# Linear attention with adaLN and a routed feed-forward on one core: state kept as a running sum in SBUF, a second PSUM bank for denominators, key rows and v, h2's norm moved on ScalarE, and a first block that loads x in one stretch

## What was changed

- TensorE writes each tile's state product, alone, into the half of the bank pN that the spread denominators have just left. DVE adds it to S_sum in SBUF, and makes S from S_sum with the mask after it has multiplied the numerators; the bank pSt is given up.
- In its place stands a second bank, pR, that takes the denominators, the key rows and v. x^T, q and k stay in pQ. The waits follow: k_rows no longer waits for q, v no longer for k's elu, k no longer for the copy of the key rows.
- The denominators' matmuls stand ahead of q's projection, no longer behind the logits, and DVE's work on them (max, reciprocal, widening) ahead of q's sum, no longer at the step's end.
- ScalarE makes h2's norm (norm2) right behind the score copy, no longer at the end of the step.
- First block: the columns of wmod that h's shift and scale need are loaded first; x is loaded in one stretch; ScalarE issues the store of the modulation rows and the load of ga, and the wait for ga is GpSimd's in the attention block; statistics of two batches of x are made in the block, no longer of four, and those of the other six in the steps of batch 0 (6 tiles a step, no longer 4).

```diff
--- before.py
+++ after.py
@@ -160,8 +160,11 @@
     mean1, rstd1 = sb("mean1", [P, NT + 4, 2]), sb("rstd1", [P, NT + 4])
     shift1 = sb("shift1", [P, NT + 4])
     stats1 = sb("stats1", [P, TB, 6])
-    work1, bits1 = sb("work1", [P, NT // 2 + 4]), sb("bits1", [P, NT // 2 + 4], I32)
-    x_in, stat_done, mv_done = [sem(f"x_in{n}") for n in range(B // 2 + 1)], sem("stat_done"), sem("mv_done")
+    EARLY = 2
+    work1, bits1 = sb("work1", [P, NT - EARLY * TB + 4]), sb("bits1", [P, NT - EARLY * TB + 4], I32)
+    x_in = [sem(f"x_in{n}") for n in range(EARLY + (B - EARLY) // 2)]
+    stat_done, mv_done = sem("stat_done"), sem("mv_done")
+    bc_in = sem("bc_in")
     newton1, norm1_ready = sem("newton1"), sem("norm1_ready")
 
     def moments(dve, ts):
@@ -199,24 +202,18 @@
         pT = tmp.enter_context(nc.psum_tensor("pT", [P, 4, B], F32))
         small_in, wq_in = sem("small_in"), sem("wq_in")
         silu_done, mod_done, modT_done = sem("silu_done"), sem("mod_done"), sem("modT_done")
-        ga_parts, mod_ready, mod_out, bc_in = sem("ga_parts"), sem("mod_ready"), sem("mod_out"), sem("bc_in")
+        ga_parts, mod_ready, mod_out, wmod_in = sem("ga_parts"), sem("mod_ready"), sem("mod_out"), sem("wmod_in")
         made, hi_done, zeroed = sem("masks_made"), sem("hi_done"), sem("zeroed")
         with nc.Block() as block:
             @block.sync
             def _(sp):
                 sp.dma_start(cT[:, :, :], c_d).then_inc(small_in, 16)
-                sp.dma_start(wmod[:, :, :], wmod_d).then_inc(small_in, 16)
+                sp.dma_start(wmod[:, :, 0:2 * E], wmod_d[:, :, 0:2 * E]).then_inc(small_in, 16)
                 sp.dma_start(gate[:, :, :], gate_d).then_inc(small_in, 16)
-                for n in range(B // 2):
-                    sp.dma_start(X1[:, n * TB:(n + 1) * TB, :], x_t[:, n * TB:(n + 1) * TB, :]).then_inc(x_in[n], 16)
-                sp.wait_ge(mod_ready, 3)
-                sp.dma_start(mod_d, mrow[:, :, :]).then_inc(mod_out, 16)
-                sp.wait_ge(mod_out, 16)
-                sp.dma_start(ga[:, :, :], mod_d[:, GA, :].rearrange("(o b) e -> o b e", o=1).broadcast_to([P, B, E])).then_inc(bc_in, 16)
-                for n in range(B // 2, B):
-                    sp.dma_start(X1[:, n * TB:(n + 1) * TB, :], x_t[:, n * TB:(n + 1) * TB, :]).then_inc(x_in[B // 2], 16)
-                sp.wait_ge(bc_in, 16)
-                sp.wait_ge(small_in, 48)
+                for n in range(B):
+                    sp.dma_start(X1[:, n * TB:(n + 1) * TB, :], x_t[:, n * TB:(n + 1) * TB, :]).then_inc(x_in[n if n < EARLY else (n + EARLY) // 2], 16)
+                    if n == 0:
+                        sp.dma_start(wmod[:, :, 2 * E:6 * E], wmod_d[:, :, 2 * E:6 * E]).then_inc(wmod_in, 16)
 
             @block.scalar
             def _(act):
@@ -226,22 +223,27 @@
                 act.activation(sT[:, :, :], cT[:, :, :], ACT.Silu).then_inc(silu_done, 1)
                 act.wait_ge(wq_in, 32)
                 act.activation(wq_hi[:, :, :], wq_raw[:, :, :], ACT.Copy).then_inc(hi_done, 1)
+                act.wait_ge(mod_ready, 3)
+                act.dma_start(mod_d, mrow[:, :, :]).then_inc(mod_out, 16)
+                act.wait_ge(mod_out, 16)
+                act.dma_start(ga[:, :, :], mod_d[:, GA, :].rearrange("(o b) e -> o b e", o=1).broadcast_to([P, B, E])).then_inc(bc_in, 16)
 
             @block.tensor
             def _(pe):
                 pe.wait_ge(small_in, 48)
                 pe.wait_ge(silu_done, 1)
-                for n in range(3):
-                    for c in range(EC):
-                        mm = pe.matmul(pm[0:B, n, :], sT[:, c, :], wmod[:, c, 512 * n:512 * n + 512],
-                                       start=c == 0, stop=c == EC - 1)
-                mm.then_inc(mod_done, 1)
-
                 for j in range(4):
                     for c in range(EC):
                         mm = pe.matmul(pT[:, j, :], wmod[:, c, P * j:P * j + P], sT[:, c, :],
                                        start=c == 0, stop=c == EC - 1)
                 mm.then_inc(modT_done, 1)
+
+                pe.wait_ge(wmod_in, 16)
+                for n in (1, 2):
+                    for c in range(EC):
+                        mm = pe.matmul(pm[0:B, n, :], sT[:, c, :], wmod[:, c, 512 * n:512 * n + 512],
+                                       start=c == 0, stop=c == EC - 1)
+                mm.then_inc(mod_done, 1)
 
             @block.gpsimd
             def _(pool):
@@ -274,9 +276,13 @@
                 dve.wait_ge(made, 7)
                 dve.tensor_reduce(odd_even[:, :], blocks[:, :, :].rearrange("p (h e) d -> p e h d", e=2)[:, :, :, 0],
                                   AX.X, ALU.add)
-                for n in range(B // 2):
+                for n in range(EARLY):
                     dve.wait_ge(x_in[n], 16)
                     moments(dve, range(n * TB, (n + 1) * TB))
+                    if n == 0:
+                        dve.wait_ge(modT_done, 1)
+                        dve.tensor_copy(shiftT[:, :, 0:B], pT[:, 0:2, :])
+                        dve.tensor_scalar(scaleT[:, :, 0:B], pT[:, 2:4, :], 1.0, None, ALU.add)
                 dve.wait_ge(mod_done, 1)
                 mp = pm[0:B, :, :].rearrange("b n f -> b (n f)").rearrange("b (k e) -> b k e", k=6)
                 dve.tensor_copy(mrow[:, SB, :], mp[:, 3, :]).then_inc(mod_ready, 1)
@@ -289,10 +295,7 @@
                 dve.tensor_scalar(mag[:, :, :], mag[:, :, :], 0.25, None, ALU.max).then_inc(ga_parts, 1)
                 dve.wait_ge(ga_parts, 3)
                 dve.scalar_tensor_tensor(mrow[:, GA:GB + 1, :], sgn[:, :, :], -1.0, mag[:, :, :], ALU.add, ALU.mult).then_inc(mod_ready, 1)
-                dve.wait_ge(modT_done, 1)
-                dve.tensor_copy(shiftT[:, :, 0:B], pT[:, 0:2, :])
-                dve.tensor_scalar(scaleT[:, :, 0:B], pT[:, 2:4, :], 1.0, None, ALU.add)
-                first_norm(dve, 0, NT // 2, 0)
+                first_norm(dve, 0, EARLY * TB, 0)
 
 
     xn = [sb(f"xn{n}", [P, 2, E]) for n in range(2)]
@@ -305,7 +308,7 @@
     qz = [sb(f"qz{n}", [P, EC, 2 * P]) for n in range(2)]
     krow = [sb(f"krow{n}", [P, 2, E]) for n in range(2)]
     A = [sb(f"A{n}", [P, 4, 4, P]) for n in range(2)]
-    S = sb("S", [P, EC, P])
+    S, S_sum = sb("S", [P, EC, P]), sb("S_sum", [P, EC, P])
     den, den_inv = sb("den", [P, 2 * H]), sb("den_inv", [P, 2 * H])
     den_wide, spread_den = sb("den_wide", [P, 2, E]), sb("spread_den", [P, EC, P])
     o_hi = [sb(f"o_hi{n}", [P, EC, P], F32R) for n in range(2)]
@@ -323,15 +326,14 @@
 
     pS4 = ps("pS4", [P, 4, 512])
     pN = ps("pN", [P, 2, EC, P])
-    pSt = ps("pSt", [P, 512])
     pO = ps("pO", [P, 512])
-    pQ = ps("pQ", [P, 512])
+    pQ, pR = ps("pQ", [P, 512]), ps("pV", [P, 512])
 
     names = ("xT_done sc_done krow_done pr_done num_done st_done ht_done q_done lg_done k_done v_done "
              "ohi h32_done sc_copied krow_out q_parts k_parts v_out h2T_out den_done den_widened spread_done spread_out wo_step "
              "xn_done olo hhi hlo sc_masked x1_done x1_stats mv2 state_out den_ok den_inv o_done k_summed k_carried qz_done "
              "newton2 xn2_done lg_out sc_selected k_done_el q_el h2_scaled h2_done "
-             "mu2_kept q_spread norm2_ready below")
+             "q_spread norm2_ready below S_added")
     s = {n: sem(n) for n in names.split()}
     h2_stored = [sem(f"h2_stored{n}") for n in range(2)]
     sc_in = sem("sc_in")
@@ -384,7 +386,7 @@
         def _(pe):
             def x_transpose(b, p):
                 wait(pe, "xn_done", pairs(b, p, 2))
-                wait(pe, "v_out", pairs(b, p - 1))
+                wait(pe, "k_done_el", pairs(b, p - 1))
                 for t in range(2):
                     for c in range(EC):
                         mm = pe.transpose(pQ[:, c * 2 * P + t * P:c * 2 * P + t * P + P], xn[p % 2][:, t, c * P:c * P + P], ident[:, :])
@@ -392,10 +394,11 @@
 
             def denominators(b, p):
                 wait(pe, "qz_done", pairs(b, p))
+                wait(pe, "v_out", pairs(b, p))
                 for t in range(2):
                     for c in range(EC):
-                        at = 2 * X + t * H + c * HC
-                        mm = pe.matmul(pO[:, at:at + HC], qz[p % 2][:, c, t * P:t * P + P], blocks[:, :, 0], start=True, stop=True)
+                        at = t * H + c * HC
+                        mm = pe.matmul(pR[:, at:at + HC], qz[p % 2][:, c, t * P:t * P + P], blocks[:, :, 0], start=True, stop=True)
                 mm.then_inc(s["den_done"], 1)
 
             def spread(b, i):
@@ -418,21 +421,20 @@
                 mm.then_inc(s[name], 1)
 
             def v(b, p):
-                wait(pe, "k_done_el", pairs(b, p))
+                wait(pe, "krow_out", pairs(b, p - 1))
                 for t in range(2):
                     for c in range(EC):
                         l = slice(t * P, t * P + P)
```

(74 more changed lines are left out.)

## What the kernel has to compute

```python
def _linear_attention(x, W_qkv, W_out):          # H=16 heads of D=16, chunks of 64
    q = (elu(q) + 1.0) * scale
    k = elu(k) + 1.0
    def step(carry, inp):
        S, Z = carry
        qi, ki, vi = inp
        attn = einsum('bhld,bhmd->bhlm', qi, ki) * causal
        num = einsum('bhlm,bhme->bhle', attn, vi) + einsum('bhld,bhde->bhle', qi, S)
        den = attn.sum(-1) + einsum('bhld,bhd->bhl', qi, Z)
        S = S + einsum('bhmd,bhme->bhde', ki, vi)
        Z = Z + ki.sum(axis=2)
        return ((S, Z), (num, den))
    out = num / maximum(den, 1e-06)[..., None]
    return out @ W_out.T

mod = (silu(c) @ wmod).reshape(8, 6, 1, -1)      # sa, ca, ga, sb, cb, gb
h = layernorm(x) * (1 + ca) + sa
x = x + ga * linear_attention(h)
h = layernorm(x) * (1 + cb) + sb                 # h2: feeds the router and the experts
x = x + gb * ffn(h)
```

## Baseline

| what | value |
|---|---|
| median of 3 runs | 1632.05 us (1629.54 to 1634.76) |
| profiled execution: its own time, and span of the trace | 1632.89 us, 1630.9 us |
| TensorE granted clock, mean of the core | 0.93 of full speed |
| busy: PE, DVE, ACT, POOL | 1336.8 (82%), 753.6 (46%), 636.5 (39%), 796.1 (49%) us |
| first block | 0 to 45.8 us |
| attention block, first and last score copy of ScalarE start at | 66.7 and 720.6 us |

### Profiler output for the unedited kernel

One profiled execution on the slowest core, in us unless ns is written; L12 is line 12 of the kernel. 1 busy time (PEld: TensorE's weight loads), 2 busy tenths in 40 slices (PEclk: granted clock), 3 DMA queues, 4 the chain that ended last, 5 costly groups with the idle time before them and its releaser, 6 DMA issues. The chain is left out here.

```text
span 1630.9 us, 31859 instructions
## 1 busy us (share of the span) xinstructions
PE 1336.8 (82%) x10035; PEld 1126.6 (69%) x10037; DVE 753.6 (46%) x1480; ACT 636.5 (39%) x1149; POOL 796.1 (49%) x689
## 2 busy tenths in 40 slices
PE   2578788878797979782589969988999999988997
PEld 0467677767676767672378757877878778767886
DVE  4266656565656565653577641211211112114766
ACT  0444565656565656552123222322333223222332
POOL 1223454545454545453126766555665565605564
PEclk7788998999999999995699989999999999998999
DMA  6600020202020202002114553444444443413543
GB/s 197 211 2 1 14 72 15 72 13 71 13 71 13 71 10 74 7 25 90 65 55 137 168 178 128 149 154 167 154 148 148 154 161 122 162 59 104 165 139 109
DMA packets 94617, 157.63 MB, mean 97 GB/s; under 512 B 7512, under 2 KB 72536, under 8 KB 94304
## 3 DMA queue, kind: packets, MB, share of 16 engines
q1 hardware_dynamic: 59872, 99.70, 18.2%
q0 software_dynamic: 11008, 33.57, 6.3%
q10 hardware_dynamic: 23680, 23.60, 4.4%
HBM read 103.85 MB, written 52.99 MB: 96 GB/s over the span
## 5 line engine op out<-in xcount | busy, mean ns | idle before, releaser
L1450 POOL TENSOR_TENSOR w_hi<-raw,nought 128x1024 fp32r<-128x1024 f32 x64 | 121.2, 1893 | 181.8 <-DMA raw<-in_rw 168.5
L1587 DVE TENSOR_TENSOR r_prod<-r_U,r_act_g 128x512 f32<-128x512 f32 x84 | 58.1, 692 | 264.2 <-ACT r_act_g L1549 264.2
L1506 PE MATMUL r_D<-w_down,aT 128*128 x672 | 159.2, 380 | 1.6 <-ACT r_ys L1563 1.6
L1452 POOL TENSOR_TENSOR w_lo<-raw,w_hi 128x1024 fp32r<-128x1024 f32 x64 | 151.6, 2368 | 5.0
L1549 ACT ACTIVATE r_act_g<-r_G 128x512 f32<-128x512 f32 x84 | 50.2, 597 | 244.8 <-PE r_U L87 244.8
L690 POOL TENSOR_SCALAR_AFFINE_SELECT A<-A 128x1536 f32<-128x1536 f32 x64 | 99.1, 1548 | 81.4 <-ACT A L627 81.4
L1506 PEld LDWEIGHTS r_D<-w_down,aT 128*128 128x128 f32 x672 | 121.3, 191 | 15.3 <-issue 2.3
L85 PE MATMUL pQ<-h_hi,wq_lo 128*128 128x256 f32 x264 | 86.9, 329 | 47.8 <-DVE h_lo L731 33.3
L1065 POOL DMA_INDIRECT slot_rows<-s_to_scale,s_where x64 | 72.8, 1137 | 84.7 <-DVE s_where L1216 66.7
L699 POOL TENSOR_TENSOR h2s<-xn,sc 128x512 f32<-128x512 f32 x32 | 40.5, 1267 | 143.1 <-ACT xn L577 129.3
L669 POOL TENSOR_TENSOR q_odd_even<-qT,odd_even 128x256 f32<-128x256 f32 x132 | 78.3, 617 | 65.2 <-DVE qT L746 64.6
(11 more groups left out here) (212 smaller groups left out, 3952.5 us busy)
## 6 DMA issues: line engine op xcount, KB each, us to landing
raw<-in_rw SPq DMA_DIRECT2D x64, 512.0 KB, 5.4
w_down<-in_rw SPq DMA_DIRECT2D x32, 512.0 KB, 3.7
slot_rows<-X SPq DMA_DIRECT2D x24, 512.0 KB, 6.4
r_rows<-slot_rows ACTq DMA_DIRECT2D x44, 256.0 KB, 2.9
slot_results<-r_ys ACTq DMA_DIRECT2D x42, 256.0 KB, 2.9
X<-in_x SPq DMA_DIRECT2D x8, 1024.0 KB, 12.6
h_rows<-h POOLq DMA_DIRECT2D x32, 256.0 KB, 2.6
s_rows<-h_rows SPq DMA_DIRECT2D x16, 512.0 KB, 4.4
```

The costliest lines, as they stand in the source:

```text
L1450: pool.tensor_tensor(w_hi[:, k, w], raw[k][:, w], nought[:, :].broadcast_to([P, W3]), ALU.add).then_inc(w_lead, 1)
L1452: pool.tensor_tensor(w_lo[:, k, w], raw[k][:, w], w_hi[:, k, w], ALU.subtract).then_inc(w_ready, 1)
L1506: mm = pe.matmul(pD[:, 0:E], aT[k % 2][:, j, :], w_down[:, bass.ds(slot, 1), j * E:(j + 1) * E].rearrange("p a w -> p (a w)"), start=j == ...
L1587: dve.tensor_tensor(prod[j % 2][:, :], pU[j % 2][:, :], act_g[j % 2][:, :], ALU.mult).then_inc(s["mul_done"], 1)
```

## Measured

Change in run time: -5.5%.

The changed kernel took 1543.36 us (median of 4 runs, 1538.93 to 1545.92) against 1630.85 us of the kernel before (4 runs): a ratio of 0.9451, 95% interval 0.9435 to 0.9466.

What follows compares the result with a forecast made beforehand. TensorE's fixed order was taken to set the attention block's pace. Savings of 17 us (first block), 43 us (steady batches) and 4 us (batch 0) sum to 64 us, so 1568 us; predicted 1570 us, range 1550 to 1600 us.

Steps and rivals of the forecast that it cites:

- The first block: Start of kernel: x loaded in one stretch lets the attention block start at 28.5 us for 45.78, 17 us earlier.
- Steady batches: Attention after batch 0: TensorE's waits for den_wide and key rows' copy go, 1.44 plus 0.1 us, x 28 pairs = 43 us.
- The strongest way to the other side: Attention pairs: early denominators wait for GpSimd's key-sum product, over 2 us a pair, about 64 us, ending at 1635; slower 0.03.
- Batch 0: First attention batch: den_wide wait of 2.26 us goes, longer DVE statistics take some back; 1 us a pair, 4 us in all.
- The extra DVE work: DVE in attention: the extra add, about 0.42 us a tile, falls into DVE's waits for ScalarE.

## Afterwards

### Why the time fell by more than was predicted

**The main cause.** TensorE's fixed order sets the pace of the attention block, and the change ended waits in it by several parts, two of which need each other in all batches but the first: denominators made before q's projection instead of behind the logits, and h2's norm made early on ScalarE, so that GpSimd has its product with the key sums ready for the denominators. With the denominators alone put back the kernel took 1580.4 us, with the norm alone put back 1584.4 us, with both 1600.2 us, against 1543.4 changed and about 1631 before. The 21 us by which the two together exceed the sum of each alone (56.8 against 15.8 and 19.8) is their interaction. The shorter first block gave 13 us more, and what is left, 19 us by difference, belongs to the second bank and the running sum in SBUF, which no run takes apart. The forecast fell short most in batch 0, where the early denominators ended waits and the granted clock rose with them (15.3 us for 4).

**The first block: right.** It was forecast that loading x in one stretch starts the attention block 17 us earlier; it started 16.6 us earlier (29.2 us for 45.8), though x, the statistics and the wait for ga were changed together and no run tells them apart. With the first block put back the whole lost 13.3 us only, in part since the statistics that moved into batch 0 cost 2.9 us there, and 2.2 us in batch 1.

**Steady batches: nearly right in size, in part by luck, and too simple in cause.** The forecast took 1.54 us a pair off, nearly all of it from the waits for den_wide and for the key rows' copy, 43 us in all. Batches 1 to 7 gave 49.3 us. In the fifth batch these two waits came to 5.3 us and both went; other waits fell by 2.6 us, and TensorE got a new one of 1.6 us, for o_lo, the low part of the scaled numerators, which DVE now makes behind more work. That is 6.3 us less (14.3 to 8.0), by chance what 1.54 us a pair makes for four pairs; the rest is 1.5 us of matmul time. Batch 1 gave only 2.9 us: at its start DVE has the norm's chain for 52 tiles ahead of the sums of k, and TensorE's early denominators wait 4.84 us for GpSimd's product with them. And the forecast put the end of the wait for den_wide down to the earlier denominators alone. That wait was 3.9 us in a batch before, 1.5 us with denominators and norm both late, 0.8 us with the denominators alone late, and 2.2 us in the kernel before with only the norm moved: bank, running sum and norm end most of it. The norm's move stood in no term of the sum, and putting it back costs 41 us.

**The strongest way to the other side was a real one, held off by the norm.** The forecast named it: the early denominators might wait for GpSimd's product. With h2's norm put back they waited 1.3 us for it, twice a batch, and the kernel lost 41 us; a steady batch took 80.0 us in the mean, 1.6 us more than with the denominators late as well. The forecast gave it over 2 us in each pair and named no condition for it; its total of 1635 us should have been 1632 us by its own terms. In the changed kernel the fifth batch has no such wait; batch 0 has it twice, 2 us each.

**Batch 0: the term that failed.** It was forecast to give 4 us and gave 15.3 us. The forecast counted the wait for den_wide (2.26 us a pair) and took more than half of it back for DVE's longer statistics, as DVE was thought to pace this batch. But the statistics cost little once the denominators come before them: two tiles more a step cost 2.9 us in the whole batch. And no term stood for TensorE's granted clock, the share of its full speed that the chip lets it run at. Before, it was 0.86 as a mean in batch 0: behind waits of 2 to 3 us it fell for some us to the lower of its two levels, 1.2 GHz instead of 2.4, as in the 3.4 us that began 0.7 us behind the wait of 2.26 us for den_wide (0.51, and matmuls of 128x256 at 0.41 us each for 0.28). After, the wait at that place was 0.84 us and the clock stayed full; the mean was 0.93. TensorE stood still for 6.8 us less, and the same matmuls took 8.5 us less (69.2 to 60.7). From the two mean clocks I estimate that about 7 us of the 8.5 are the clock's (0.14 of 86.9 us less 0.07 of 71.7 us). With the denominators alone put back batch 0 took 89.1 us at 0.83, with TensorE busy 69.3 us. The Trainium skill, "TensorE: Matmul & The Clock Gate", section "HAM oscillation — how this bites in real kernels", describes this for another kernel: its matmuls waited for DMA between bursts, and each next burst began at the lower clock. The traces show the same here with waits for DVE.

**The end of the attention: missed.** No gain was forecast behind the last score copy; 6.0 us came. There h2 of the last batch is worked off with nothing beside it, norm, GpSimd and TensorE one after the other, 5.46 us a pair before and 4.10 us after, because the next pair's norm is now done when GpSimd comes to it. With the norm alone put back that stretch took 42.5 us for 37.2, and with the norm alone moved in the kernel before 38.0 us for 43.2.

**The extra DVE work: its add right in size, the mask overlooked.** The forecast gave the extra add per tile 0.42 us, and the add took that (0.42 us, the median of 56). What it left out is the mask S, which is now made from S_sum: it took 0.41 to 1.49 us, in the mean of the fifth batch 0.77 us for 0.41 before, as it now reads only SBUF and runs into GpSimd's operations; with the norm put back it took 1.28 us in the mean. That the extra work fits into DVE's waits was forecast. Only TensorE's new wait for o_lo, 1.6 us in the fifth batch, speaks against it; no run has the add or the mask away, so what they cost is not shown.

The sum of the misses: batch 0 11.3 us, batches 1 to 7 6.3 us, the end and what is behind it 6.9 us, the start 0.8 us; that is 25.3 us, and 64 + 25.3 is the 89.3 us between the two traces.

### What to carry to other kernels

When an engine's fixed order is shortened by moving an operation ahead, find what feeds that operation and move the feeder too: here each of the two moves gave 16 to 20 us without the other and the two together 57 us. Where TensorE waits often, price a wait that goes at its own length and then look at the granted clock of that stretch: if it is below full, the matmuls behind the wait may get faster as well, in batch 0 here by as much again (8.5 us of matmul time beside 6.8 us of standing still); where the clock was 0.98 already, it was 1.5 us beside 6.3. And walk through each moved line in every stage where it runs, the drain at the end too.

### What the runs showed of the hardware

With h2's norm put back, TensorE's matmuls of 128x256 went from 0.28 to 0.41 us, the lower of the clock's two levels, a little over a microsecond after a wait of 1.32 us; a wait of 1.58 us had ended 4.8 us before it did. The step took 13.8 us for 8.9. In the batch before, the step with the first such wait took 12.2 us at a mean clock of 0.86, the step with the second 10.8 us at full clock. The same order of work thus swung between 77.8 and 82.9 us a batch, at mean clocks of 0.98 and 0.90.

In the same kernel a small DVE operation that reads two SBUF tensors, the mask S, took 0.41 us with GpSimd idle and 2.46 us with two GpSimd operations running over it (484.63 to 485.89 and 485.84 to 487.38 us); it ended 0.3 us behind the second. The same mask reading PSUM before the change took 0.39 to 0.43 us in all 64 tiles, beside running operations of GpSimd too. The Trainium skill, "SBUF — State Buffer", section "Who interferes with whom", says that a DVE tensor_tensor with both inputs in SBUF contends with GpSimd's reads, and that a DVE instruction with at most one SBUF input doesn't, outside the modes in which DVE uses two ports. These numbers agree.
